# Marking the two chosen experts by match-and-replace instead of by index in a macaron block with a mixture of experts

## What was changed

The top two values are copied into a row padded with a very low number; match-and-replace puts a huge number where the logits equal one of them, and a not-equal against the logits gives the mask `picked`, whose column for the shared expert is 1 from the start. The weights of all 16 experts come from one tanh of 2l - v1 - v2, and one fused instruction computes (tanh + 1) * mask. The factor 0.5 of the weights moves into the addition of the residual. The shared expert's tanh becomes an instruction of its own. The logits' rows are padded to 24 columns. Six fills on GpSimd are added at the start.

```diff
+LW = RW + 6
+LOWEST = -3.0e38
...
             for s in ffns:
                 pool.memset(ch[s][:].bitcast(F32), 0.0).then_inc(s_gpc, 1)
-            pool.wait_ge(s_gpc, 5)
+                pool.memset(lg[s][:], LOWEST).then_inc(s_gpc, 1)
+                pool.memset(two[s][:], LOWEST).then_inc(s_gpc, 1)
+                pool.memset(picked[s][:], 1.0).then_inc(s_gpc, 1)
+            pool.wait_ge(s_gpc, 11)
...
 def tanh
-                    act.wait_ge(s_rt[s], u * RT + 3)
-                    nc.scalar.activation(th[s][:], th[s][:], ACT.Tanh, scale=0.5).then_inc(s_th[s], 1)
+                    act.wait_ge(s_rt[s], u * RT + 5)
+                    nc.scalar.activation(th[s][:, :, NE], lg[s][:, :, NE], ACT.Tanh, scale=0.5)
+                    nc.scalar.activation(th[s][:, :, 0:NE], th[s][:, :, 0:NE], ACT.Tanh, scale=0.5).then_inc(s_th[s], 1)
...
 def logits
-                    nc.vector.tensor_copy(th[s][:, :, 2], lg[s][:, :, NE])
                     dve.wait_ge(s_rt[s], done + 2)
-                    nc.vector.tensor_tensor(th[s][:, :, 0], top[s][:, :, 0], top[s][:, :, 1], ALU.subtract)
-                    nc.vector.tensor_tensor(th[s][:, :, 1], top[s][:, :, 1], top[s][:, :, 0],
-                                            ALU.subtract).then_inc(s_rt[s], 1)
+                    nc.vector.tensor_tensor(both[s][:], top[s][:, :, 0], top[s][:, :, 1], ALU.add).then_inc(s_rt[s], 1)
+                    nc.vector.tensor_copy(two[s][:, :, 0:2], top[s][:, :, 0:2]).then_inc(s_rt[s], 1)
+                    dve.wait_ge(s_rt[s], done + 3)
+                    nc.vector.scalar_tensor_tensor(
+                        th[s][:, :, 0:NE], lg[s][:, :, 0:NE], 2.0, both[s][:].unsqueeze(2).to_broadcast([P, NT, NE]),
+                        ALU.mult, ALU.subtract).then_inc(s_rt[s], 1)
...
 def index
+                    dve.wait_ge(s_rt[s], u * RT + 4)
+                    dve.sem_inc(s_agg, 1)
                     for j in range(NT):
-                        ins = nc.vector.max_index(idx[s][:, j, :], top[s][:, j, :], lg[s][:, j, 0:NE])
+                        ins = nc.vector.match_replace(gone[s][:, j, :], two[s][:, j, :], lg[s][:, j, :], -LOWEST)
...
 def pick
-                    dve.wait_ge(s_rt[s], done + 4)
-                    nc.vector.tensor_copy(idxf[s][:], idx[s][:, :, 0:2]).then_inc(s_rt[s], 1)
-                    dve.wait_ge(s_rt[s], done + 5)
-                    nc.vector.tensor_tensor(
-                        eq[s][:], iota.unsqueeze(1).to_broadcast([P, 2 * NT, NE]),
-                        idxf[s][:].rearrange("p j k -> p (j k)").unsqueeze(2).to_broadcast([P, 2 * NT, NE]),
-                        ALU.is_equal).then_inc(s_rt[s], 1)
+                    dve.wait_ge(s_rt[s], u * RT + 6)
+                    nc.vector.tensor_tensor(picked[s][:, :, 0:NE], gone[s][:, :, 0:NE], lg[s][:, :, 0:NE],
+                                            ALU.not_equal).then_inc(s_rt[s], 1)
...
 def weigh
-                    nc.vector.tensor_scalar(w2[s][:], th[s][:, :, 0:2], 0.5, 0.5, ALU.mult,
-                                            ALU.add).then_inc(s_rt[s], 1)
-                    nc.vector.tensor_scalar(cb[s][:, :, NE], th[s][:, :, 2], 0.5, 0.5, ALU.mult, ALU.add)
-                    dve.wait_ge(s_rt[s], done + 1)
-                    nc.vector.tensor_tensor(
-                        eq[s][:], eq[s][:],
-                        w2[s][:].rearrange("p j k -> p (j k)").unsqueeze(2).to_broadcast([P, 2 * NT, NE]),
-                        ALU.mult).then_inc(s_rt[s], 1)
-                    dve.wait_ge(s_rt[s], done + 2)
-                    by_k = eq[s][:].rearrange("p (j k) e -> p j k e", k=2)
-                    nc.vector.tensor_tensor(cb[s][:, :, 0:NE], by_k[:, :, 0, :], by_k[:, :, 1, :],
-                                            ALU.add).then_inc(s_rt[s], 1)
-                    dve.wait_ge(s_rt[s], done + 3)
+                    dve.wait_ge(s_rt[s], u * RT + 7)
+                    nc.vector.scalar_tensor_tensor(cb[s][:], th[s][:], 1.0, picked[s][:], ALU.add,
+                                                   ALU.mult).then_inc(s_rt[s], 1)
+                    dve.wait_ge(s_rt[s], u * RT + 8)
...
-                after, half = {"f1": ("at", 0.5), "at": ("f2", 1.0), "f2": ("out", 0.5)}[s]
+                after, half = {"f1": ("at", 0.25), "at": ("f2", 1.0), "f2": ("out", 0.25)}[s]
```

More of the change, by code:

```diff
@@ L58 @@
 ROWS = (slice(0, P // 2), slice(P // 2, P))
-C_ID, C_HM, C_IO, C_SEL = 0, P, 2 * P, 2 * P + NE
+C_ID, C_HM, C_SEL = 0, P, 2 * P
 C_REP = C_SEL + SPREAD * P
@@ L239, in macaron @@
         ident = cst[:, C_ID:C_ID + P]
-        iota = cst[:, C_IO:C_IO + NE]
         xs = {n: sb(f"x_{n}", [P, NT, P]) for n in ("f1", "at", "f2", "out")}
@@ L254, in macaron @@
         ffns = ("f1", "f2")
-        lg = {s: sb(f"lg_{s}", [P, NT, RW]) for s in ffns}
+        lg = {s: sb(f"lg_{s}", [P, NT, LW]) for s in ffns}
         top = {s: sb(f"top_{s}", [P, NT, 8]) for s in ffns}
[L257 to L261, removed]
+        two = {s: sb(f"two_{s}", [P, NT, 8]) for s in ffns}
+        both = {s: sb(f"both_{s}", [P, NT]) for s in ffns}
+        gone = {s: sb(f"gone_{s}", [P, NT, LW]) for s in ffns}
+        th = {s: sb(f"th_{s}", [P, NT, NE + 1]) for s in ffns}
+        picked = {s: sb(f"picked_{s}", [P, NT, NE + 1]) for s in ffns}
         cb = {s: sb(f"cb_{s}", [P, NT, NE + 1]) for s in ffns}
@@ L313, in macaron @@
             "v_ready", "kv_done", "cum_done", "prod_done", "attn_out"))
-        RT = 9
+        RT = 8
         block = ctx.enter_context(nc.Block())
@@ L499, in _ @@
             act.dma_start(wu_s[:], wu).then_inc(s_win["wu"], 16)
-            act.wait_ge(s_gpc, 5)
+            act.wait_ge(s_gpc, 11)
             nc.scalar.activation(unused[:], ones[:], ACT.Silu).then_inc(s_unused, 1)
@@ L689, in f @@
                     dve.wait_ge(s_lgp[s], u + 1)
-                    nc.vector.reduce_sum(lg[s][:], pt[:, 0:2 * NT * RW].rearrange("p (j t c) -> p j c t", t=2, c=RW),
+                    nc.vector.reduce_sum(lg[s][:, :, 0:RW], pt[:, 0:2 * NT * RW].rearrange("p (j t c) -> p j c t", t=2, c=RW),
                                          mybir.AxisListType.X).then_inc(s_rt[s], 1)
@@ L713, in f @@
                 def f(u, i, steady):
-                    done = u * RT
-                    dve.wait_ge(s_rt[s], done + 4)
-                    nc.vector.tensor_copy(idxf[s][:], idx[s][:, :, 0:2]).then_inc(s_rt[s], 1)
-                    dve.wait_ge(s_rt[s], done + 5)
-                    nc.vector.tensor_tensor(
-                        eq[s][:], iota.unsqueeze(1).to_broadcast([P, 2 * NT, NE]),
-                        idxf[s][:].rearrange("p j k -> p (j k)").unsqueeze(2).to_broadcast([P, 2 * NT, NE]),
-                        ALU.is_equal).then_inc(s_rt[s], 1)
+                    dve.wait_ge(s_rt[s], u * RT + 6)
+                    nc.vector.tensor_tensor(picked[s][:, :, 0:NE], gone[s][:, :, 0:NE], lg[s][:, :, 0:NE],
+                                            ALU.not_equal).then_inc(s_rt[s], 1)
                 return f
@@ L726, in f @@
                 def f(u, i, steady):
-                    done = u * RT + 6
                     dve.wait_ge(s_th[s], u + 1)
-                    nc.vector.tensor_scalar(w2[s][:], th[s][:, :, 0:2], 0.5, 0.5, ALU.mult,
-                                            ALU.add).then_inc(s_rt[s], 1)
-                    nc.vector.tensor_scalar(cb[s][:, :, NE], th[s][:, :, 2], 0.5, 0.5, ALU.mult, ALU.add)
-                    dve.wait_ge(s_rt[s], done + 1)
-                    nc.vector.tensor_tensor(
-                        eq[s][:], eq[s][:],
-                        w2[s][:].rearrange("p j k -> p (j k)").unsqueeze(2).to_broadcast([P, 2 * NT, NE]),
-                        ALU.mult).then_inc(s_rt[s], 1)
-                    dve.wait_ge(s_rt[s], done + 2)
-                    by_k = eq[s][:].rearrange("p (j k) e -> p j k e", k=2)
-                    nc.vector.tensor_tensor(cb[s][:, :, 0:NE], by_k[:, :, 0, :], by_k[:, :, 1, :],
-                                            ALU.add).then_inc(s_rt[s], 1)
-                    dve.wait_ge(s_rt[s], done + 3)
+                    dve.wait_ge(s_rt[s], u * RT + 7)
+                    nc.vector.scalar_tensor_tensor(cb[s][:], th[s][:], 1.0, picked[s][:], ALU.add,
+                                                   ALU.mult).then_inc(s_rt[s], 1)
+                    dve.wait_ge(s_rt[s], u * RT + 8)
                     if steady or u > 0:
@@ L844, in run @@
                 if not steady and i == -1:
-                    dve.wait_ge(s_gpc, 5)
+                    dve.wait_ge(s_gpc, 11)
                     side["f1.stats"](0, i, steady)
@@ L1083, in constants @@
                 c[h * HD + k, C_HM + h * HD + e] = 1.0
-    c[:, C_IO:C_IO + NE] = np.arange(NE)
     for m in range(SPREAD * P):
```

## The computation

```python
x = x + 0.5 * ffn(layernorm(x))
x = x + attn(layernorm(x))        # q * cumsum(k v) per head, 16 heads of 8
x = x + 0.5 * ffn(layernorm(x))

def ffn(x):                        # x: [N, 128]
    shared = silu(x @ sg.T) * (x @ su.T) @ sd.T * sigmoid(x @ shared_gate.T)
    logits = x @ gate_w.T          # 16 experts
    rw, sel = top_k(softmax(logits), 2)
    rw = rw / rw.sum(-1)           # weights of the two chosen experts
    combine = zeros(N, 16).at[arange(N), sel].set(rw)
    g, h = split(einsum('nd,edf->nef', x, w_gate_up))
    return einsum('nef,efd,ne->nd', silu(g) * h, w_down, combine) + shared
```

## Where the time went without the edit

| What | Value |
|---|---|
| Time, median of 3 runs | 706.11 us (703.88 to 707.45) |
| Span of the profiled execution | 701.0 us |
| TensorE matmul busy | 589.9 us, 84% |
| VectorE busy | 598.7 us, 85% |
| ScalarE busy | 347.2 us, 50% |
| GpSimd busy | 373.7 us, 53% |
| Routing on VectorE, x16 each, mean of one: tanh input copy L697; subtractions L699, L700 | 256; 166, 161 ns |
| compare L719; scalings L730, L732; product L734; sum L740 | 293; 354, 162; 293; 286 ns |
| tanh of 12 elements on ScalarE L519, x16, mean of one | 213 ns |

### Its profile

How to read it: one execution, slowest core, us unless ns; L and a number is a source line. 1 busy time by engine, 2 the same in 40 slices (tenths; PEclk the granted TensorE clock), 3 DMA queues, 4 the chain that set the end, 5 groups by cost and what they waited for, 6 DMA issues and landing times. The chain is left out here.

```text
span 701.0 us, 9032 instructions
## 1 busy us (share of the span) xinstructions
PE 589.9 (84%) x2394; PEld 417.0 (59%) x2394; DVE 598.7 (85%) x1224; ACT 347.2 (50%) x633; POOL 373.7 (53%) x299
## 2 busy tenths in 40 slices
PE   2888778987899888988899888988899888976796
PEld 1675336754666556755676556755576656632574
DVE  4677878999899998899889998899889987887874
ACT  3755214743565445754556435753556444620473
POOL 4545243556644765556644666556735655524452
PEclk9999898999999999999999999999999999988997
DMA  6000000000000000000000000000000000000000
GB/s 208 15 1 0 16 1 1 0 17 0 16 0 1 15 16 0 2 15 0 15 0 0 15 15 0 0 15 0 15 0 0 1 15 2 0 1 0 0 16 15
DMA packets 11325, 7.91 MB, mean 11 GB/s; under 512 B 704, under 2 KB 10912, under 8 KB 11296
## 3 DMA queue, kind: packets, MB, share of 16 engines
q1 hardware_dynamic: 10864, 6.80, 3.1%
q10 hardware_dynamic: 432, 0.78, 0.3%
HBM read 5.48 MB, written 2.10 MB: 11 GB/s over the span
## 5 line engine op out<-in xcount | busy, mean ns | idle before, releaser
L478 POOL TENSOR_TENSOR sc<-sg,cs 128x512 f32<-128x512 f32 x128 | 171.0, 1337 | 143.6 <-ACT cs L571 133.1
L787 DVE TENSOR_TENSOR hl<-h,hh 128x512 fp32r<-128x512 f32 (+1 forms) x176 | 156.1, 887 | 30.5 <-ACT hh L580 29.9
L580 ACT ACTIVATE hh<-h 128x512 fp32r<-128x512 f32 (+1 forms) x176 | 111.0, 631 | 128.6 <-DVE h L796 127.6
L568 ACT ACTIVATE sg<-pg 128x512 f32<-128x512 f32 (+1 forms) x176 | 105.0, 597 | 95.6 <-PE pg L866 94.5
L461 POOL TENSOR_TENSOR prod<-cum,qT 128x512 f32<-128x512 f32 x64 | 96.3, 1505 | 100.6 <-DVE cum L778 84.3
L796 DVE TENSOR_TENSOR h<-pu,sc 128x512 f32<-128x512 f32 (+1 forms) x176 | 119.6, 680 | 6.9 <-POOL sc L478 6.7
L778 DVE TENSOR_TENSOR_SCAN cum<-ones,kv 128x512 f32<-128x512 f32 x64 | 119.5, 1867 | 4.7
L988 PE MATMUL py<-hh,wd_h 128*128 128x512 f32 (+1 forms) x176 | 86.8, 493 | 29.6 <-DVE hl L787 29.6
L478 POOL TENSOR_TENSOR sc<-sg,cs_shared 128x512 f32<-128x512 f32 (+1 forms) x48 | 64.2, 1337 | 58.9 <-ACT sg L568 35.0
L968 PE MATMUL pa<-prod,mix 128*128 128x512 f32 x128 | 68.8, 627 | 16.4 <-POOL prod L461 16.3
L571 ACT ACTIVATE cs<-pc 128x512 f32<-128x512 f32 x128 | 75.9, 593 | 0.6 <-PE pc L1013 0.6
(11 more groups left out here) (146 smaller groups left out, 931.0 us busy)
## 6 DMA issues: line engine op xcount, KB each, us to landing
x_next<-in_x SPq DMA_DIRECT2D x8, 256.0 KB, 2.7
out<-x_out SPq DMA_DIRECT2D x8, 256.0 KB, 2.3
cst<-in_const SPq DMA_DIRECT2D x1, 904.0 KB, 8.2
wg_s<-in_wg SPq DMA_DIRECT2D x1, 688.0 KB, 5.0
wu_s<-in_wu ACTq DMA_DIRECT2D x1, 688.0 KB, 8.5
wd_s<-in_wd SPq DMA_DIRECT2D x1, 640.0 KB, 9.7
cst<-in_const ACTq DMA_DIRECT2D x1, 64.0 KB, 2.9
wq_s<-in_wq SPq DMA_DIRECT2D x1, 64.0 KB, 5.1
```

The costliest lines, as they stand in the source:

```text
L478: nc.gpsimd.tensor_tensor(sc[0:w, b % BUFS], sg[0:w, b % BUFS], spread_in(b)[0:w], ALU.mult).then_inc(s_sc, 1)
L568: nc.scalar.activation(sg[0:w, b % BUFS], pg[0:w, :], ACT.Silu).then_inc(s_sg, 1)
L580: nc.scalar.activation(hh[0:w, b % BUFS], h32[0:w, b % BUFS], ACT.Copy).then_inc(s_hh, 1)
L787: nc.vector.tensor_tensor(hl[0:w, b % BUFS], h32[0:w, b % BUFS], hh[0:w, b % BUFS].bitcast(F32), ALU.subtract).then_inc(s_hlo, 1)
```

## Expected

VectorE was taken to set the pace around the routing: a net 1.1 us a routing, 18 us in all, counted as 10 to 18, of which 7 to 12 us reach the end. Forecast 697 us, range 688 to 705.

## On the chip

The edit saved 3.0% of the run time.

The changed kernel takes 684.36 us (median of 6 runs, 681.94 to 688.57) against 706.09 us (median of 6, 703.88 to 707.45): a ratio of 0.9702, 95% interval 0.9672 to 0.9732.

The account below looks back on a forecast made before the run.

Parts of the forecast that it names:

- the sum of 7 to 12 us: Kernel time gained at the routings: nearly all eight second-stage routings' saving and a third to a half of the first-stage ones'.
- that the next instruction may inherit: In VectorE's routing, some long means are stalls that may pass on, so 0.6 to 1.1 us a routing was counted.
- VectorE sets the pace around the routing: Between routing steps VectorE works with hardly a gap while TensorE waits, 14.5 us for the weights and 29.6 for hl.
- The work saved: VectorE instructions per routing, 16 routings: 3.36 us removed, 2.2 us added, net 1.1 us, 18 us in all.
- the 10 to 18 us that were counted: VectorE time saved over all routings, at 0.6 to 1.1 us each, allowing for overlap and inherited stalls.
- first-stage routings reach the end by a third to a half: About a third to a half of the first-stage routings should reach the end, since TensorE has its blocks between.
- The tanh and the fills: Costs against the gain: a second tanh on ScalarE, about 0.2 us, and six small fills at the start, at most 1 us.
- the strongest way to a slower kernel: Later, doubled tanh delays silu, GpSimd's product and h by 0.4 us a routing while stalls only move: about 710 us.

## Looking back

### Why the prediction was wrong

The main cause of the measured gain is that two stalls per iteration vanished, in which VectorE stood still while GpSimd worked on sc, the product of the silu and the expert weights that VectorE's h needs. Before, VectorE's subtraction for hl (the low half of h) behind the first layer's routing started at 302.12 us, 0.05 us after sc, and took 1.77 us in place of 0.68. The low half of the expert weights in the second layer started 0.01 us after sc and took 1.33 us in place of 0.23. The shorter routing brings VectorE to both places ahead of sc. With the old routing kept in full, and GpSimd only made to wait at two blocks an iteration until VectorE had made hl of the block two earlier, the kernel took 692.5 us against 705.8: 13.3 us, 61% of the 21.7 us. The other 8.4 us are what is left for the shorter routing. No run shows them by themselves, and the wait shifts other work too: it lengthens the next normalization from 1.11 to 1.91 us.

**The step that failed is the sum of 7 to 12 us, from which the forecast of 697 us came.** It priced the instructions that the change removes and adds, and it took stalls only as something "that the next instruction may inherit", a reason to count less. It had no term for stalls of instructions that the change leaves as they are. Those two stalls vanished; taken away by GpSimd's wait, with no work removed, they gave 13.3 us, more than the whole sum.

Point by point:

- **That VectorE sets the pace around the routing, so that a shorter routing pays: right.** The forecast named the waits of TensorE for the expert weights (14.5 us) and for hl (29.6 us); they fell to 2.6 and 23.9 us. Measured between the same products h, the gain of an iteration lies in the two stretches with the routings, 24.98 to 23.57 us and 8.89 to 7.25 us. The rest stayed at 45.9 us.
- **The work saved: about right in size.** The forecast was 3.36 us removed and 2.2 added a routing. By mean durations the added instructions came to about 2.55 us: match-and-replace with loads 1.00, addition 0.22, copy 0.16, the fused 2l-v1-v2 0.23, not-equal 0.46 and the fused weight 0.48. The last two take 0.23 us when they meet nothing. So 0.8 us a routing are saved, 13 us in 16 routings; with overlapping instructions counted once, the replaced ones fell from 43.5 to 33.5 us of VectorE's time, 10.0 us, the lower end of the 10 to 18 us that were counted. The 8.4 us left over for it on the path lie within the 7 to 12 us of the sum, as far as a remainder can tell.
- **"some long means ... are stalls that the next instruction may inherit": right for some stalls, wrong for those that mattered.** The forecast saw that the cast of the indices took 0.17 us in one routing and 0.66 in another. Stalls of that kind did stay, on the new not-equal (0.71 us in the second layer) and on the fused weight (0.90 us in the first). The stalls at the end of the routings were not inherited: once VectorE was ahead of sc, GpSimd began after it, and 2 x 1.1 us an iteration were gone, at the price of 0.1 us more for sc. One of them could be read in the forecast's own rows: the low half of the weights with 1.33 us.
- **That first-stage routings reach the end by a third to a half: wrong.** The stretch behind the first layer's routing gained 1.64 us, the one with the second layer's 1.41. The wait of GpSimd alone took 1.08 and 0.79 us out of them; the change took another 0.56 and 0.62. So what is not the stalls reaches the end about as well in the first layer as in the second.
- **The tanh and the fills: no cost that the traces show.** The later and doubled tanh, which was the strongest way to a slower kernel, holds up the next silu little: from the sum of the logits to the silu's start it was 1.49 us before and 1.62 after, at the second layer. The six fills were done at 2.37 us, while VectorE's first input came at 4.31 us. No run takes either away by itself.

The runs with added work show a step. Two added instructions in each routing of the changed kernel cost 3.2 us, four cost 24.2 us, and four with GpSimd made to wait 12.5 us. The 11.8 us between the last two are no added work; the two meetings are back: with four, hl started at 386.52 us, 0.14 us behind sc, and took 1.68 us.

Whether an instruction is held beside sc differs with its operands. In the kernel before, hl reads two tensors from SBUF, the on-chip memory, and takes from 0.656 to 1.769 us over 176 instructions; h, in the same shape, reads one of its two from PSUM, where TensorE writes its results. It runs wholly inside an instruction of GpSimd 60 times, and takes from 0.672 to 0.697 us. The page "SBUF — State Buffer" of the Trainium skill, section "Who interferes with whom", says that a VectorE instruction with two SBUF inputs contends with a GpSimd instruction that reads SBUF, over a lock that only one of them holds, and that the order of issue decides which one blocks. By that rule, the trace agrees, with 1.77 us for an hl that began 0.05 us late and 0.69 us for one that began 0.47 us early. Two inputs from SBUF are not the only case in these traces. The cast of the indices, with one, took 0.66 us where it began inside sc and 0.17 where GpSimd was idle:

```profile
353.48 1.30 POOL L478 TENSOR_TENSOR sc<-sg,cs_shared 128x512 f32<-128x512 f32 x1 [1.31 <-ACT sg L568]
354.15 0.66 DVE L717 CAST idxf_f<-idx_f 128x8 f32<-128x8 uint32 x1
...
377.03 0.17 DVE L717 CAST idxf_f<-idx_f 128x8 f32<-128x8 uint32 x1
```

The spans of the two profiles differ by 16.1 us, less than the 21.7 us between the medians. Part of that is a meeting at the start of the profile after: the first normalization took 3.88 us there and 1.11 in the profile before, as GpSimd's weight subtraction began at 7.39 us, during it, and not at 8.01. The first product h came at 24.38 us in place of 22.29. The kernel before with the wait of GpSimd had it too (3.96 us), the changed kernel with two added instructions did not (1.11 us), so it is not the change's. How often it fell into the timed runs is open. The rest lies in which executions were profiled: the profile before, with 701.0 us, is shorter than the span of each of 13 timed runs of that kernel (701.7 to 706.7 us), and the profile after is of an execution of 686.7 us, 2.4 above its median.

### What to carry to other kernels

Where an instruction's mean is far above its median, as with hl (0.887 and 0.683 us), look at what runs on GpSimd at its start. Here 1.1 us hung on an instruction that started 0.01 or 0.05 us behind sc, and about 0.6 us saved at a routing was worth 1.4 to 1.6 us once the two stalls went with it. Before shortening such an engine's work, try to order the two engines by one semaphore: here a wait of GpSimd on two blocks an iteration gave 13.3 us without removing an instruction.

### What the runs showed that was not expected

- Holding an engine back made the kernel faster, twice: by 13.3 us on the kernel before, and by 11.8 us on the one with four added instructions. The forecast had no place for that.
- The meeting works in both directions, and what the later one loses depends on how much the earlier one had left. When hl started 0.47 us ahead of sc, and had 0.22 us left, sc lasted 1.38 us in place of 1.27; when hl started 0.26 us ahead (at 374.19 us before), sc lasted 1.58 us; when sc was 0.05 us ahead, hl lasted 1.77 us in place of 0.68.
- The meetings before were as exact as the schedule: 0.05 and 0.01 us behind sc at the places shown, and the stretches with the routings repeat from one iteration to the next, 24.94 and 24.98 us, 8.89 and 8.89 us.
- The changed kernel still has such meetings elsewhere. The attention's scan cum takes 1.22 us alone; five times in the iteration shown it starts 0.12 to 0.22 us behind sc and takes 2.13 to 2.24 us. What they cost in the kernel's time no run measured. The first of them:

```profile
378.01 1.22 DVE L772 TENSOR_TENSOR_SCAN cum<-ones,kv 128x512 f32<-128x512 f32 x1
...
380.93 1.30 POOL L482 TENSOR_TENSOR sc<-sg,cs_shared 128x512 f32<-128x512 f32 x1
381.13 2.17 DVE L772 TENSOR_TENSOR_SCAN cum<-ones,kv 128x512 f32<-128x512 f32 x1
```
